# A fused attention and ternary feed-forward kernel: GpSimd's roundings chained, some of its work handed to VectorE or moved

## What was changed

GpSimd waits for each of its roundings before it issues the next. The fp16 remainders of chunks 0 and 1 are all taken by VectorE. Tile 0 of w1/w2 is scaled and rounded by GpSimd in the front part, ahead of the normalisation of chunk 7, and ScalarE takes the signs of its two halves apart. VectorE's scale of w1/w2 (steps(0)) moves ahead of the statistics of chunk 7. In group 0 VectorE's last sum of absolute values of w3 stands behind chunk 2's chain of products, and TensorE's spread(1) and VectorE's steps(1) stand one unit later; GpSimd rounds tiles 9 and 10 ahead of its wait for steps(1). The normalisation of chunks 2, 4 and so on in a group ahead of a fast one ("apply" in DVE_NEXT_FAST; only group 0) stands at unit 8 instead of 7. The first step of the gates of chunks 0, 4 and 5 (decay_logit) is taken earlier on GpSimd.

```diff
@@ -274,7 +274,7 @@
 
         DOWN = 2 * HT
         DVE_NEXT_FAST = {"chain0": (0, 5), "chain1": (0, 5), "masks": (2, 7), "state": (4, 8.5), "resid": (5, 11),
-                         "norm2": (6, 11), "apply": (7, 12), "sums": (None, 12), "xlo": (9, 12), "xloS": (None, 12)}
+                         "norm2": (6, 11), "apply": (8, 12), "sums": (None, 12), "xlo": (9, 12), "xloS": (None, 12)}
         ACT_NEXT_FAST = {"gt": (2, 7), "oT": (4, 9), "xhiN": (8, 12), "xhiS": (9, 12)}
         POOL_NEXT_FAST = {"fetch": (0, 3), "norm2": (6, 11), "sums0": (7, None), "sums1": (7, None), "xlo": (7, None)}
         SP_NEXT_FAST = {"turn": (10, 12)}
@@ -311,11 +311,12 @@
         W12_AT = {0: (3, 4), 1: (5, 6), 2: (7, 8), 3: (9, 10)}
         W3_AT = {4: (0, 1), 5: (2, 3), 6: (4, 5, 6), 7: (7, 8), 8: (9, 10)}
         R12_AT = {0: (7,), 1: (8,)}
-        R12_POOL, R3_POOL = (9, 10), range(2 * DT)
+        R12_POOL, R3_POOL = (0, 9, 10), range(2 * DT)
         EXPS_AT = {11: (4,), 12: (5,), 13: (6,)}
         T_AT = {5: (3,), 6: (2,), 8: (4,), HT + 2: (1,)}
         GATES_AT = {12: (5,)}
         LATE_GATES = (1, 6)
+        EARLY_POS = (0, 4, 5)
         R3_CUT = (0, 5 * P, H)
 
         def tile(c, b):
@@ -591,12 +592,17 @@
                 nc.gpsimd.tensor_scalar(shift[:, c:c + 1], mv[:, c, 0, 0:1], rs[:, c, 0:1], -1.0,
                                         ALU.mult, ALU.mult).then_inc(rstd_ready, 1)
 
-            def gates(c):
-
-                s = scratch(c)
+            def decay_logit(c):
+
                 pool.wait_ge(z_copied, c + 1)
                 pool.wait_ge(bias_in, 64)
-                nc.gpsimd.tensor_scalar(s.z_pos, kept(c, 2, 3), bias[:, 1:2], 0.0, ALU.add, ALU.max)
+                nc.gpsimd.tensor_scalar(scratch(c).z_pos, kept(c, 2, 3), bias[:, 1:2], 0.0, ALU.add, ALU.max)
+
+            def gates(c):
+
+                s = scratch(c)
+                if c not in EARLY_POS:
+                    decay_logit(c)
                 pool.wait_ge(z_ready, c + 1)
                 pool.wait_ge(u_ready, c + 1)
                 link(nc.gpsimd.tensor_tensor(s.sp[:, 0, :], s.u_1, s.e_d, ALU.subtract))
@@ -631,13 +637,17 @@
                 for n in range(2):
                     at = nat[n][:, j * D:(j + 1) * D]
                     done = nc.gpsimd.tensor_scalar(at, at, inv[:, n:n + 1], ROUND, ALU.mult, ALU.add)
+                    if n == 0:
+                        link(done)
                 done.then_inc(pool_rounded12, 1)
+                pool.wait_ge(pool_rounded12, R12_POOL.index(j) + 1)
 
             def round3(k):
 
                 t, h = k % DT, k // DT
                 at = nat[2][:, t * H + R3_CUT[h]:t * H + R3_CUT[h + 1]]
                 nc.gpsimd.tensor_scalar(at, at, inv[:, 2:3], ROUND, ALU.mult, ALU.add).then_inc(pool_rounded3, 1)
+                pool.wait_ge(pool_rounded3, k + 1)
 
             def norm2(c):
                 pool.wait_ge(stats2_ready, c + 1)
@@ -656,20 +666,14 @@
                     xlo(c)
 
             def xlo(c):
-                if c > 1:
-                    pool.wait_ge(xT_in, tokens_in(c - 2))
-                if is_fast(c):
-                    if is_fast(c - 2):
-                        pool.wait_ge(xS_in, sums_in(c - 2))
-                    pool.wait_ge(xhi_ready, B * c + 2)
-                    for n in range(4):
-                        done = nc.gpsimd.tensor_tensor(split_S[c % 2][:, n, 1, :], xsum[:, n, :],
-                                                       split_S[c % 2][:, n, 0, :], ALU.subtract)
-                    done.then_inc(xlo0_ready, 1)
-                    return
-                pool.wait_ge(xhi_ready, B * c + 1)
-                nc.gpsimd.tensor_tensor(halves(c)[:, 0, 1, :], xn2(0), halves(c)[:, 0, 0, :],
-                                        ALU.subtract).then_inc(xlo0_ready, 1)
+                pool.wait_ge(xT_in, tokens_in(c - 2))
+                if is_fast(c - 2):
+                    pool.wait_ge(xS_in, sums_in(c - 2))
+                pool.wait_ge(xhi_ready, B * c + 2)
+                for n in range(4):
+                    done = nc.gpsimd.tensor_tensor(split_S[c % 2][:, n, 1, :], xsum[:, n, :],
+                                                   split_S[c % 2][:, n, 0, :], ALU.subtract)
+                done.then_inc(xlo0_ready, 1)
 
             def sums0(c):
 
@@ -711,6 +715,7 @@
 
             make_masks(range(3, NL))
             make_masks(range(0, 3))
+            decay_logit(0)
             norm(2)
             gates(0)
             fetch(0)
@@ -720,20 +725,25 @@
             norm(5)
             norm(6)
             norm2(0)
+            pool.wait_ge(steps_done, 1)
+            round12(0)
             norm(7)
-            xlo(0)
-            xlo(1)
             gates(2)
             fetch(2)
             gates(3)
             for u in range(UNITS):
+                if u == HT:
+                    pool.wait_ge(quantised3, HT)
+                    pool.wait_ge(quantised12, HT)
+                    for c in EARLY_POS[1:]:
+                        decay_logit(c)
                 for s, c in POOL_AT.get((0, u), ()):
                     if s != "fetch" or c == 3:
                         attn(s, c)
                 if u == 3:
+                    for j in R12_POOL[1:]:
+                        round12(j)
                     pool.wait_ge(steps_done, 2)
-                    for j in R12_POOL:
-                        round12(j)
                     for k in R3_POOL:
                         round3(k)
             gates(4)
@@ -837,18 +847,19 @@
                 nc.scalar.activation((abs_out, abs_out3)[n // 2][k % 2], tiles(nat[n][:, q * SL:(q + 1) * SL]), ACT.Abs,
                                      accum_out=abs_part[:, n, q:q + 1]).then_inc(abs_done, 1)
 
-            def sign12(j):
+            def sign12(j, weights=range(2)):
 
                 if j in R12_POOL:
                     act.wait_ge(pool_rounded12, R12_POOL.index(j) + 1)
                 else:
-                    act.wait_ge(rounded12, j + 1)
+                    act.wait_ge(rounded12, j)
                 if j >= QS:
                     act.wait_ge(w12_in[j % QS], 16 * (j // QS))
-                for n in range(2):
+                for n in weights:
                     done = nc.scalar.activation(q12[:, j % QS, n, :], nat[n][:, j * D:(j + 1) * D], ACT.Sign,
                                                 bias=unround[:, 0:1])
-                done.then_inc(quantised12, 1)
+                if n == 1:
+                    done.then_inc(quantised12, 1)
 
             def sign3(j):
 
@@ -943,10 +954,11 @@
             zcopy(5)
             evacuate_T(6)
             attn("xhi", 0)
+            sign12(0, (0,))
             guess2(1)
             vcopy(5)
             apply(7)
-            sign12(0)
+            sign12(0, (1,))
             zcopy(6)
             attn("xhi", 1)
             vcopy(6)
@@ -1316,12 +1328,11 @@
                     nc.vector.tensor_tensor(split_N[c % 2][:, :, 1, :],
                                             xn2_flat[:, HP:4 * HP].rearrange("p (n d) -> p n d", n=3),
                                             split_N[c % 2][:, :, 0, :], ALU.subtract).then_inc(xlo1_ready, 1)
-                elif s == "xlo":
-                    if c > 1:
-                        dve.wait_ge(xT_in, tokens_in(c - 2))
-                    dve.wait_ge(xhi_ready, B * c + 2)
-                    nc.vector.tensor_tensor(halves(c)[:, 1, 1, :], xn2(1), halves(c)[:, 1, 0, :],
-                                            ALU.subtract).then_inc(xlo1_ready, 1)
+                if s in ("xlo_0", "xlo_1"):
+                    b = int(s[-1])
+                    dve.wait_ge(xhi_ready, B * c + b + 1)
+                    nc.vector.tensor_tensor(halves(c)[:, b, 1, :], xn2(b), halves(c)[:, b, 0, :],
+                                            ALU.subtract).then_inc((xlo0_ready, xlo1_ready)[b], 1)
 
             nc.vector.memset(unround[:, :], -ROUND)
             nc.vector.memset(sc[:, :, :], 0.0)
@@ -1363,16 +1374,17 @@
             attn("resid", 1)
             sum_up(0)
             attn("apply", 0)
+            steps(0)
             mean_var(7)
-            steps(0)
             attn("norm2", 1)
-            round12(0)
+            attn("xlo_0", 0)
+            attn("xlo_1", 0)
+            apply(7)
             quick_norm2(1)
-            apply(7)
-            attn("xlo", 0)
             attn("apply", 1)
             evacuate_T(C - 1)
-            attn("xlo", 1)
+            attn("xlo_0", 1)
+            attn("xlo_1", 1)
             round12(1)
             gates(2)
             round12(2)
@@ -1435,19 +1447,19 @@
                     if u > HT:
                         for c in GATES_AT.get(u, ()):
                             gates(c)
+                    if u < HT:
+                        for s, c in DVE_AT.get((g, u), ()):
+                            attn(s, c)
                     if g == 0 and u == 0:
                         link(absum(11))
```

(16 more changed lines are left out.)

## What the kernel has to compute

```python
x = x + gated_delta(layernorm(x), Wq, Wk, Wv, Wo, Wb, bb, Wd, bd)
    # beta = sigmoid(x Wb + bb), delta = softplus(x Wd + bd)
    # S = beta * S + delta * k v ; o = q S ; out = o Wo
q(w) = clip(round(w / (mean(|w|) + 1e-8)), -1, 1)
x = x + (sigmoid(layernorm(x) q(w1).T) * (layernorm(x) q(w2).T)) q(w3).T
    # w1, w2: 1408 x 512, w3: 512 x 1408
```

## Baseline

| | before |
|---|---|
| median of 3 runs | 312.73 us (312.71 to 312.97) |
| the profiled execution: time, span | 312.53 us, 310.7 us |
| PE (TensorE matmuls) busy | 303.8 us, 98% |
| DVE (VectorE) busy | 255.2 us, 82% |
| ACT (ScalarE) busy | 186.1 us, 60% |
| POOL (GpSimd) busy | 182.5 us, 59% |
| granted TensorE clock, mean | 1.00 |
| chain of waits, shares of the span | PE 77%, DVE 12%, POOL 5%, issue 4%, ACT 1% |

### Its profile

One profiled execution on the slowest core, in us unless ns is written; L12 is line 12 of the kernel. 1 busy time (PEld: TensorE's weight loads), 2 busy tenths in 40 slices (PEclk: granted clock), 3 DMA queues, 4 the chain that ended last, 5 costly groups with the idle time before them and its releaser, 6 DMA issues.

```text
span 310.7 us, 7351 instructions
## 1 busy us (share of the span) xinstructions
PE 303.8 (98%) x2604; PEld 216.6 (70%) x2604; DVE 255.2 (82%) x555; ACT 186.1 (60%) x414; POOL 182.5 (59%) x424
## 2 busy tenths in 40 slices
PE   7999999999999999999999999999999999999996
PEld 5999788874545444478788644778876448888885
DVE  6888999999989999999787979497777845459985
ACT  3678898879876463636556454365655405776450
POOL 7298805589980486995475896753467302755400
PEclk9999999999999999999999999999999999999999
DMA  7999910477784307530000049100000790000004
GB/s 181 355 392 390 409 72 2 65 144 94 141 108 81 70 18 135 104 117 2 2 4 1 2 92 212 70 2 2 3 2 0 111 230 34 3 0 2 3 0 135
DMA packets 55412, 29.43 MB, mean 95 GB/s; under 512 B 46800, under 2 KB 48336, under 8 KB 55376
## 3 DMA queue, kind: packets, MB, share of 16 engines
q1 hardware_dynamic: 55056, 28.97, 37.0%
q10 hardware_dynamic: 320, 0.00, 0.1%
HBM read 13.89 MB, written 4.19 MB: 58 GB/s over the span
## 4 chain that ended last, share of the span: by engine, by line
PE 77%; DVE 12%; POOL 5%; issue 4%; ACT 1%; DVEq 0%; POOLq 0%; ACTq 0%
PE ffn L1895 23%; PE pd L1895 8%; PE ffn L1613 7%; PE pd L1810 6%; PE ffn L1810 6%; PE ffn L1781 6%; PE pd L1638 4%; PE lev L1703 3%; PE lev L1824 3%; PE ffn L1601 2%; PE lev L1661 2%; DVE sc L1273 2%; PE oc L1824 1%; DVE X L1211 1%; PE ffn L1627 1%
## 5 line engine op out<-in xcount | busy, mean ns | idle before, releaser
L1895 PE MATMUL ffn<-w_nat,w12T 128*128 128x256 f16 x468 | 63.8, 273 | 0.2 <-DVE q L1460 0.2
L1895 PEld LDWEIGHTS ffn<-w_nat,w12T 128*128 128x128 f16 x468 | 45.0, 98 | 10.7 <-issue 2.6
L697 POOL TENSOR_TENSOR xnT<-xnT,q 128x256 f32<-128x256 f32 x28 | 21.9, 781 | 37.3 <-ACT xnT L1030 26.7
L1781 PE MATMUL ffn<-w_nat,w12T 128*128 128x512 f16 x176 | 39.2, 379 | 0.2 <-DVE xnT L1419 0.2
L1810 PE MATMUL ffn<-w3T,w_nat 128*128 128x512 f16 x176 | 38.6, 379 | 0.0
L1895 PE MATMUL ffn<-w_nat 128*128 128x256 f16 x216 | 32.4, 273 | 0.0
L1810 PEld LDWEIGHTS ffn<-w3T,w_nat 128*128 128x128 f16 x176 | 17.2, 98 | 20.6 <-issue 0.6
L1781 PEld LDWEIGHTS ffn<-w_nat,w12T 128*128 128x128 f16 x176 | 16.8, 98 | 20.7 <-issue 1.5
L1460 DVE SCALAR_TENSOR_TENSOR q<-ffn,w_nat 128x256 f32<-128x256 f32 x33 | 14.0, 423 | 17.3 <-PE ffn L1895 16.9
L1895 PE MATMUL pd<-w_nat 128*128 128x256 f16 x180 | 27.0, 273 | 0.0
L1613 PE MATMUL ffn<-xnT,w_proj 128*128 128x256 f32 x112 | 25.7, 383 | 0.7 <-issue 0.7
(11 more groups left out here) (243 smaller groups left out, 715.8 us busy)
## 6 DMA issues: line engine op xcount, KB each, us to landing
x_sb<-in_L_attn_x_dram SPq DMA_DIRECT2D x16, 256.0 KB, 7.4
out_dram<-x_sb SPq DMA_DIRECT2D x15, 256.0 KB, 2.6
w_nat<-in_L_ffn_w_dram SPq DMA_DIRECT2D x2, 1536.0 KB, 13.2
w_nat<-in_L_ffn_w_dram SPq DMA_DIRECT2D x2, 1408.0 KB, 14.7
w_nat<-in_L_ffn_w_dram SPq DMA_DIRECT2D x2, 1280.0 KB, 13.2
w_proj<-in_L_attn_Wv_dram SPq DMA_DIRECT2D x1, 256.0 KB, 5.1
wo<-in_L_attn_Wo_dram SPq DMA_DIRECT2D x1, 256.0 KB, 13.9
out_dram<-x_sb SPq DMA_DIRECT2D x2, 128.0 KB, 1.7
```

Of the source, the lines that this page charges most:

```text
L697: nc.gpsimd.tensor_tensor(hid_f32(g, u)[:, HP:2 * HP], sig[:, u % 2, HP:2 * HP], up[:, u % 2, HP:2 * HP], ALU.mult).then_inc(pool_hid, 1)
L1781: done = nc.tensor.matmul(bank[n % 3][:, :], w12T[:, a * DT + t, u * P:(u + 1) * P], xT(g)[:, part, t, :], start=t == 0 and part == 0, sto ...
L1895: done = nc.tensor.matmul(out[:, 0:HP], weights[:, t, u * P:(u + 1) * P], tokens[:, part, t, :], start=first and t == 0 and part == 0, sto ...
```

## Expected

TensorE, busy for 98% of the span, was taken as the bound. +0.8 us by the output tiles (containing -0.5 + 0.6), then -0.4 us, made +0.4 us at most, say +0.3 us: 313.0 us, range 311.8 to 313.9 us.

## Timing with the edit

The edit cost 0.56% of the run time.

| | before | after |
|---|---|---|
| median | 312.85 us (4 runs beside it) | 314.37 us (4 runs, 314.34 to 314.54) |
| ratio to before, 95% interval | 1 | 1.0056 [1.0044, 1.0069] |
| span of the profiled execution | 310.7 us | 312.5 us |
| PE / DVE / ACT / POOL busy | 303.8 / 255.2 / 186.1 / 182.5 us | 304.5 / 253.6 / 186.3 / 182.3 us |
| chain of waits: PE / DVE / POOL / issue | 77 / 12 / 5 / 4% | 71 / 15 / 6 / 5% |

What follows compares the result with a forecast made beforehand.

Steps and rivals of the forecast that it cites:

- TensorE bounds the kernel, and only its waits can change: Whole kernel: TensorE is busy for 98% of the span, no matmul goes, so only gaps where it waits can change.
- The wait of 0.5 us for the last sum of w3 closes, behind work that is ready: Before spread(1), moved a unit later behind ready work: TensorE's wait of 0.5 us for the last sums of w3 closes.
- The first gain of the sum: At spread(1): 0.5 us gained, given back by about 0.6 us of waiting for the copy of oT.
- The copy of oT opens a wait of 0.6 us: Chunk 2's output projection: fourth rounding of w3 about 0.8 us later, oT behind ScalarE's signs; about 0.6 us wait opens.
- The estimate of 0.1 us for each wait between roundings: GpSimd's eight roundings of w3, each waiting for the one before: an estimated 0.1 us for each round trip.
- The term put at nothing: GpSimd's roundings of w3: each taken at 7.50 / 8 = 0.94 us, with only the round trip added.
- The late normalisation costs about 0.8 us at the output tiles: Output tiles' eleventh matmul: chunk 2's normalisation and last high part come 1.2 us later, about 0.8 us becomes a wait.
- That wait swallows what was lost before it: By the output tiles: +0.8 us in total, in which the first pair (-0.5 + 0.6) is contained.
- 0.4 us are won back at chunk 4's chain: Chunk 4's chain of products, behind the output tiles: GpSimd's early gate step closes TensorE's wait, -0.4 us.
- The slower way, that the first fast group would wait for chunk 2's transposes and chunk 3's sums: First fast group: late normalisation delays transposes and chunk 3's sums, so it starts late, 314.0 us.

## Afterwards

### Why the prediction was wrong

The main cause of the slowdown, outright: two pieces of work were put late in VectorE's in-order program, the scale of w3 behind chunk 2's masks and chunk 2's normalisation behind a hidden product, and each cost TensorE about 0.9 us, one after the other. With chunk 2's normalisation alone back at its old unit the kernel took 313.28 us, with the scale of w3 alone moved ahead of the masks 313.39 us, by the ratios each 1.0 us less than with the whole change; with both it took 312.42 us, ratio 0.9994 [0.9985, 1.0003], so that the slowdown was gone. The prediction named both waits but forecast 313.0 us for the 314.37 us that was measured, with an upper bound of 313.9 us.

- *TensorE bounds the kernel, and only its waits can change.* This held. Its busy time changed from 303.8 to 304.5 us, and its waits from 50 to 140 us grew from 1.7 to 3.2 us.
- *The wait of 0.5 us for the last sum of w3 closes, behind work that is ready.* The wait closed, but the work was not ready. TensorE got to the start of unit 3 earlier and waited 0.8 us there for VectorE's hidden product of unit 1 (the product of a tile's gate and up results), and began it 0.14 us later than before. The seven products of chunk 2's chain, now ahead of the sum, took from 72.30 to 76.39 us, against 74.19 to 77.67 us before, 0.6 us more; VectorE was busy without a gap, so the hidden product came at 78.81 us instead of 78.39 us. The first gain of the sum was zero: TensorE even lost 0.2 us from the start of group 0 to unit 3.
- *The copy of oT opens a wait of 0.6 us.* The mechanism was right, and the wait was 0.74 us. But ScalarE was released for its signs, ahead of that copy, at 90.16 us instead of 88.50 us, 1.7 us later, where 0.8 us was forecast. The start of the roundings of w3 was mis-sized: 0.9 us later (forecast 0.3 us), because VectorE's scale was done only at 85.63 us. The estimate of 0.1 us for each wait between roundings was about right: 0.12 us, three of them 0.34 us. The term put at nothing was the roundings themselves: even with the waits left out the first four took 0.43 us longer (3.98 us against 3.55 us), as two of them instead of one ran beside a remainder of VectorE, at over 1.1 us instead of 0.8 us. That the wait came out near the forecast is luck, since TensorE reached unit 3 0.14 us later than before, not 0.5 us earlier. As a step in TensorE's timeline, from unit 3 to the output projection, it cost 0.9 us. Leaving out the waits between the roundings alone shortened TensorE's wait to 0.42 us; the kernel took 313.65 us, 0.4 us less by the ratio, which is within the noise.
- *The late normalisation costs about 0.8 us at the output tiles.* Taken by itself this was right: TensorE's lag behind the kernel before grew by 0.9 us, from 1.13 us at chunk 3's levels (the matmuls that read VectorE's chain of products) to 2.03 us at the end of the output tiles, and putting the normalisation back gave 1.0 us.
- *That wait swallows what was lost before it.* This is the step that failed most. It held the arrival of the last high part fixed at its old time plus 1.2 us, so that an earlier loss of TensorE only used up slack. But VectorE had become late together with TensorE, and through the same delay. ScalarE takes the sigmoid of the next hidden tile right behind the copy of oT, at 91.66 us instead of 90.00 us; VectorE stood idle for 3.16 us and began the product that reads it at 92.34 us instead of 90.99 us. From there to 110 us it had no idle gap in either kernel, so it stayed 1.2 us late up to the place of the normalisation, which then came 1.2 + 1.2 = 2.4 us later than before, and the high part was there at 118.52 us, 2.3 us later, not 1.2. The losses were added, 0.9 + 0.9 us, and the experiments with one and with both edits show it: 1.0 + 1.0 us alone, 1.9 us together, and in TensorE's timeline 1.07 + 0.86 us alone, 1.95 us together.
- *0.4 us are won back at chunk 4's chain.* This held. TensorE's lag fell by 0.33 us there; with the early step of the gates of chunks 4 and 5 undone in the kernel of 312.42 us, a wait of 0.50 us for that chain returned, and it took 312.97 us, ratio 1.0014 [1.0005, 1.0023].
- *The slower way, that the first fast group would wait for chunk 2's transposes and chunk 3's sums.* It was not this: TensorE went from the output tiles into that group at 134.12 us without a wait.
- *Not forecast:* TensorE waits 0.8 us for chunk 7's normalised input, which stands behind GpSimd's early rounding of a weight tile. It cost nothing: a wait of 0.5 us a little later closed, and group 0 began 0.05 us earlier than before.

With the steps as measured in TensorE's timeline the sum is 0.1 (up to unit 3) + 0.9 (oT) + 0.1 (up to chunk 3's levels) + 0.9 (normalisation) - 0.3 (chunk 4's chain) = 1.7 us, which is the 0.56%.

The reordered sum of w3 gained about 0.4 us in the traces, though not where it was forecast. With the old order restored in the kernel of 312.42 us it took 312.93 us, ratio 1.0008 [0.9999, 1.0017] against 0.9994 [0.9985, 1.0003]; the two intervals touch, so the whole times alone leave it open. TensorE reached unit 3 0.22 us earlier, but GpSimd's gate arithmetic then ran beside VectorE's chain, single instructions took 0.46 to 0.50 us instead of 0.20 to 0.23 us, its roundings of w3 began 0.74 us later, and a wait of 0.3 us for oT opened. What stays open is whether VectorE's operations are what lengthens GpSimd's instructions beside them: the two coincide in every trace, but no run took one of the two away.

### What to carry to other kernels

When TensorE is 98% busy and the helpers run in fixed order, read for each moved operation who waits for the last thing that now stands behind it, on every engine, not only who waits for the operation itself. Two new waits one after the other add up if the engine that feeds the second has become late along with the first and has no idle time to catch up, as VectorE here from 92 to 110 us; take the later one as swallowing the earlier only if that engine has such idle time between them. A wait that closes is a gain only if the next thing in TensorE's order is there: look at the engine that feeds it, and if that engine has no gap, expect the wait to come back one step on.

### What the runs showed of the hardware

A wait of GpSimd for its own previous rounding cost about 0.12 us: three roundings of 128x768 float32 in a row took 2.91 us with two waits between them, and 2.66 us without, in the kernel before as well. The eight roundings with all waits took 8.89 and 8.98 us, without 7.50 us; that difference is more than the waits, because the same rounding took from 0.80 to 1.33 us (128x640) and from 0.91 to 1.47 us (128x768) in the kernel after.

VectorE's chain products were slower beside GpSimd's gate arithmetic. One line of the view of that instruction for each kernel (duration in ns: min, median, max), after, with the chain from 72.8 us, and then with the old order, from 74.6 us:

```profile
L1223 DVE TENSOR_TENSOR X<-X,tmk x6: 425/564/736, 72.8 to 76.0; 128x256 f32<-128x256 f32 x6
```

```profile
L1223 DVE TENSOR_TENSOR X<-X,tmk x6: 424/426/561, 74.6 to 77.1; 128x256 f32<-128x256 f32 x6
```

The sum of absolute values that changed places with them took 1.61 us in both. So the same work in another order cost VectorE 0.5 to 0.6 us (seven products in 4.09 us, against 3.57 us with the old order and 3.48 us in the kernel before). GpSimd's gate arithmetic was slower too where the chain ran beside it, 0.46 to 0.50 us instead of 0.20 to 0.23 us for one instruction. The Trainium skill, "SBUF — State Buffer", section "Who interferes with whom", says that a VectorE instruction with two inputs in SBUF contends with a GpSimd instruction that reads SBUF, and that `tensor_reduce` does not; both agree with these rows, though no run here took GpSimd's work away to prove it.
